# A decoder layer on one core: the opening's order, ScalarE in place of GpSimd for the context's normalisation, and five products of a cleared tile

## The edit

- TensorE's list begins with five products of `warm`, a 128 x 256 tile that VectorE clears as its first work. They write into bank 0, which the scores overwrite later.
- The key half of `Wkv` and `xs` are loaded by SyncE's queue behind the context; the value half by ScalarE's queue behind `cols`.
- The second copies of the rounded queries and keys move from VectorE to GpSimd (`sa_copies`); GpSimd starts on the weights' low part only after both splits.
- The context's normalisation moves from GpSimd to ScalarE (`ctx_ln`: x * rstd + shift), for which VectorE computes shift = -mean * rstd (`ctx_shift`). ScalarE also writes the unrounded `cX` (`ctx_hi`), so `ctx_low` is one subtraction.
- On ScalarE both `sa_hi` come ahead of the weights' rounding, and the copies of chunks are laced between the normalisation of batch 1, the rounding of the key weights and the padding of v.
- On VectorE the constants are rounded first, `sa_h(2)` comes ahead of `sa_low(0)`, the statistics of batch 1 and `ctx_low(0)` come after the maxima of round 0, `ctx_low(1)` after those of round 2.
- On TensorE the context of batch 0 is transposed after round 0, that of batch 1 after the first chunk of round 2. Chunks start after round 1, need only their own batch's `cTl`, and follow the rounds as 0, 3, 3, 3, 3, 4 in place of 0, 0, 3, 4, 4, 5. The first eight use banks 4, 6, 7; the others 5, 7, 4, 6.

```diff
+        warm = at("warm", 2 * P, F, o_kcl + 4 * KB)
...
+        V_BANKS = [4, 6, 7, 4, 6, 7, 4, 6] + [5, 7, 4, 6] * 2
...
             sp.dma_start(cx[:, :], d_ctx).then_inc(s_ldc, 16)
-            sp.dma_start(wkv[:, 1024:2048], d_wkv[:, 1024:2048]).then_inc(s_ldv, 16)
+            sp.dma_start(wkv[:, 0:1024], d_wkv[:, 0:1024]).then_inc(s_ldk, 16)
+            sp.dma_start(xs[:, :], d_x).then_inc(s_ldx, 16)
...
+            def sa_copies(b):
+
+                m = slice(32 * b, 32 * b + 32)
+                sq = a1.qs[:, :].rearrange("p (n r d) -> p n r d", r=4, d=HD)
+                sk = a1.ks[:, :].rearrange("p (n r d) -> p n r d", r=4, d=HD)
+                pool.wait_ge(s_kev, 2 * b + 1)
+                pool.tensor_copy(sq[:, m, 2, :], sq[:, m, 0, :]).then_inc(s_po, 1)
+                pool.wait_ge(s_kev, 2 * b + 2)
+                pool.tensor_copy(sk[:, m, 1, :], sk[:, m, 0, :]).then_inc(s_po, 1)
+
+            sa_copies(0)
+            sa_copies(1)
+            pool.wait_ge(a1.s_ksplit, 2)
             kv_low(s_vhi, 1024, s_vlo)
-            mv = st[:, 0:32].rearrange("p (t c) -> p t c", c=2)
-            for b in range(B):
-                pool.wait_ge(s_crs, b + 1)
-                for t in range(4 * b, 4 * b + 4):
-                    pool.tensor_scalar(cx[:, P * t:P * t + P], cx[:, P * t:P * t + P], mv[:, t, 0:1],
-                                       st[:, 32 + t:33 + t], ALU.subtract, ALU.mult).then_inc(s_cln, 1)
+            pool.wait_ge(s_cTl, 2)
             kv_low(s_khi, 0, s_klo)
...
+            pe.wait_ge(s_dv, 1)
+            for n in range(5):
+                pe.matmul(bank(0, 0, 2 * P), warm[:, 0:P], warm[:, :], start=True, stop=True)
             pe.wait_ge(s_ldA, 16)
...
-            for r, m in enumerate((0, 0, 3, 4, 4, 5)):
+            for r, m in enumerate((0, 3, 3, 3, 3, 4)):
                 pe_scores(pe, a1, r)
-                if r == 1:
+                if r == 0:
                     ctx_transposes(0)
-                    ctx_transposes(1)
-                for _ in range(m):
+                for k in range(m):
                     v_chunk(vn)
                     vn += 1
+                    if r == 2 and k == 0:
+                        ctx_transposes(1)
...
             act.dma_start(cols[:, :], d_cols).then_inc(s_ldc, 16)
-            act.dma_start(wkv[:, 0:1024], d_wkv[:, 0:1024]).then_inc(s_ldk, 16)
-            act.dma_start(xs[:, :], d_x).then_inc(s_ldx, 16)
+            act.dma_start(wkv[:, 1024:2048], d_wkv[:, 1024:2048]).then_inc(s_ldv, 16)
...
+            def ctx_ln(b):
+                act.wait_ge(s_cst, 2 * b + 2)
+                for t in range(4 * b, 4 * b + 4):
+                    A.activation(cx[:, P * t:P * t + P], cx[:, P * t:P * t + P], ACT.Identity,
+                                 bias=st[:, 48 + t:49 + t], scale=st[:, 32 + t:33 + t]).then_inc(s_cln, 1)
+
+            def ctx_hi(b):
                 act.wait_ge(s_cT, b + 1)
                 A.activation(cTh[:, SC * b:SC * b + SC], bank(4 + b), ACT.Identity, bias=cols[:, C_B1:C_B1 + 1],
                              scale=cols[:, C_G1:C_G1 + 1]).then_inc(s_cTh, 1)
+                if b == 1:
+                    act.wait_ge(s_cTl, 1)
+                A.activation(cX[:, :], bank(4 + b), ACT.Identity, bias=cols[:, C_B1:C_B1 + 1],
+                             scale=cols[:, C_G1:C_G1 + 1]).then_inc(s_cTh, 1)
...
+            sa_hi(0)
+            sa_hi(1)
+            act.wait_ge(s_ldv, 16)
+            A.activation(wkvh[:, 1024:2048], wkv[:, 1024:2048], ACT.Copy).then_inc(s_vhi, 1)
+            ctx_rstd(0)
+            sa_qst(0)
+            sa_qst(1)
+            ctx_ln(0)
+            ctx_hi(0)
+            ctx_rstd(1)
+            for n in range(3):
+                v_out(n)
+            ctx_ln(1)
+            v_out(3)
+            ctx_hi(1)
+            for n in range(4, 8):
+                v_out(n)
...
+            def ctx_shift(b):
+
+                dve.wait_ge(s_crs, b + 1)
+                V.scalar_tensor_tensor(out=st[:, 48 + 4 * b:52 + 4 * b], in0=mv[:, 4 * b:4 * b + 4, 0], scalar=-1.0,
+                                       in1=st[:, 32 + 4 * b:36 + 4 * b], op0=ALU.mult,
+                                       op1=ALU.mult).then_inc(s_cst, 1)
...
             def ctx_low(b):
-                dve.wait_ge(s_cTh, b + 1)
-                if b == 1:
-                    dve.wait_ge(s_cTl, 1)
-                n = v(V.tensor_scalar(cX[:, :], bank(4 + b), cols[:, C_G1:C_G1 + 1], cols[:, C_B1:C_B1 + 1],
-                                      ALU.mult, ALU.add))
-                need(n)
+                dve.wait_ge(s_cTh, 2 * b + 2)
...
-            dve.wait_ge(s_ldA, 16)
-            sa_h(0)
+            v(V.memset(warm[:, :], 0.0))
             dve.wait_ge(s_const, 3)
             V.tensor_copy(cR[:, 0:P], ident[:, :]).then_inc(s_constR, 1)
             V.tensor_copy(cR[:, P:3 * P], cS[:, :]).then_inc(s_constR, 1)
+            dve.wait_ge(s_ldA, 16)
+            sa_h(0)
             sa_h(1)
+            sa_h(2)
             sa_low(0)
-            sa_h(2)
             sa_h(3)
+            dve.wait_ge(s_ldc, 32)
+            ctx_stats(0)
             sa_low(1)
...
-            dve.wait_ge(s_ldc, 32)
-            ctx_stats(0)
             k_stack_ev(a1, 0, 2)
-            ctx_stats(1)
+            ctx_shift(0)
             k_stack_ev(a1, 1, 6)
             for r in range(6):
                 dve_max(dve, a1, r, v, need)
+                if r == 0:
+                    ctx_stats(1)
+                    ctx_low(0)
                 if r == 1:
-                    ctx_low(0)
+                    ctx_shift(1)
+                if r == 2:
                     ctx_low(1)
```

More of the change, by code:

```diff
@@ L248, in decoder_layer, with v_bank_before @@
             ("v", 4), ("v", 6)] + [("v", 2 * n + 1) for n in range(4)]
+        V_BANKS = [4, 6, 7, 4, 6, 7, 4, 6] + [5, 7, 4, 6] * 2
+        def v_bank_before(n):
+            return max((m for m in range(n) if V_BANKS[m] == V_BANKS[n]), default=None)
         block = ctx.enter_context(nc.Block())
@@ L375, in _ @@
                     pool.memset(a2.vp[:, :], 0.0).then_inc(s_po, 1)
-                    pool.wait_ge(s_po, 2)
+                    pool.wait_ge(s_po, 6)
                     pool.memset(a2.vp[:, :].rearrange("p (n c) -> p n c", c=32)[:, :, HD:HD + 1],
@@ L424, in pe_stacks @@
             pe.wait_ge(a.s_qsplit, b + 1)
+            if a is a1:
+                pe.wait_ge(s_po, 2 * b + 2)
             q_transposes(pe, a, b, bq, a.s_T)
             pe.wait_ge(a.s_ksplit, b + 1 if a is a1 else 2 * b + 2)
+            if a is a1:
+                pe.wait_ge(s_po, 2 * b + 3)
             for g in range(kg):
@@ L1288, in ctx_rstd @@
             def ctx_rstd(b):
-                act.wait_ge(s_cst, b + 1)
+                act.wait_ge(s_cst, 2 * b + 1)
                 rstd(st[:, 32 + 4 * b:36 + 4 * b], mv[:, 4 * b:4 * b + 4, 1], 1.0, e5).then_inc(s_crs, 1)
@@ L1296, in sa_qst @@
                              ACT.Copy).then_inc(a1.s_q_ev, 1)
-            sa_hi(0)
-            act.wait_ge(s_ldv, 16)
-            A.activation(wkvh[:, 1024:2048], wkv[:, 1024:2048], ACT.Copy).then_inc(s_vhi, 1)
-            sa_hi(1)
-            sa_qst(0)
-            ctx_rstd(0)
-            ctx_rstd(1)
-            sa_qst(1)
-            for b in range(B):
+            def ctx_ln(b):
[4 more added lines that the diff above has]
+            def ctx_hi(b):
                 act.wait_ge(s_cT, b + 1)
@@ L1309, in _, with v_out @@
                              scale=cols[:, C_G1:C_G1 + 1]).then_inc(s_cTh, 1)
+                if b == 1:
+                    act.wait_ge(s_cTl, 1)
+                A.activation(cX[:, :], bank(4 + b), ACT.Identity, bias=cols[:, C_B1:C_B1 + 1],
+                             scale=cols[:, C_G1:C_G1 + 1]).then_inc(s_cTh, 1)
+            def v_out(n):
+                t, half = n // 2, n % 2
+                act.wait_ge(s_vch, n + 1)
+                A.activation(vc[:, 1024 * t + 512 * half:1024 * t + 512 * half + 512], bank(V_BANKS[n]),
+                             ACT.Copy).then_inc(s_vev, 1)
+            sa_hi(0)
[15 more added lines that the diff above has]
+                v_out(n)
             act.wait_ge(s_ldk, 16)
             A.activation(wkvh[:, 0:1024], wkv[:, 0:1024], ACT.Copy).then_inc(s_khi, 1)
+            for n in range(8, 12):
+                v_out(n)
             act.wait_ge(s_zero, 3)
@@ L1314, in _ @@
                          ACT.Copy).then_inc(a1.s_vp, 1)
-            for n in range(16):
-                t, half = n // 2, n % 2
-                act.wait_ge(s_vch, n + 1)
-                A.activation(vc[:, 1024 * t + 512 * half:1024 * t + 512 * half + 512], bank(4 + n % 4),
-                             ACT.Copy).then_inc(s_vev, 1)
+            for n in range(12, 16):
+                v_out(n)
             act_maxrows(act, a1, 0, 4)
@@ L1797, in ln_stats @@
             def ln_stats(k, src, t0=0, t1=NT):
-                dve.wait_ge(s_st, k) if k else dve.wait_ge(s_cst, 2)
```

(1 more changed line is left out.)

21 lines of the change are left out of this document (9 added, 12 removed).

## The computation

```python
def decoder(x, ctx_1024):            # x (2, 256, 128), ctx (2, 512, 128), float32
    a = causal_attention(x @ W1 + b1)            # 16 heads of 8, W1 128 x 384
    x = layernorm(x + a @ Wp + bp)
    xn = layer_norm(ctx, g1, b1)                 # the context
    ln = layer_norm(x, g2, b2)                   # the latents
    q = ln @ Wq                                  # 16 heads of 64
    k, v = split(concat([xn, ln], 1) @ Wkv)      # Wkv 128 x 2048: k and v of 1024 each
    x = layernorm(x + softmax(q k^T / 8) v @ Wout)
    return layernorm(x + ffn(x))                 # grouped attention, gate, 8 experts, top 1
```

## Where the time went without the edit

| what | us |
|---|---|
| median of three timed runs | 353.95 (353.24 to 354.13) |
| the profiled execution | 354.14 |
| its span, first to last instruction | 352.1 |
| TensorE busy | 304.8 (87%) |
| VectorE busy | 238.2 (68%) |
| ScalarE busy | 193.5 (55%) |
| GpSimd busy | 152.7 (43%) |

### Profiler output for the unedited kernel

How to read it: one execution, slowest core, us unless ns; L and a number is a source line. 1 busy time by engine, 2 the same in 40 slices (tenths; PEclk the granted TensorE clock), 3 DMA queues, 4 the chain that set the end, 5 groups by cost and what they waited for, 6 DMA issues and landing times.

```text
span 352.1 us, 7683 instructions
## 1 busy us (share of the span) xinstructions
PE 304.8 (87%) x3072; PEld 240.0 (68%) x3072; DVE 238.2 (68%) x439; ACT 193.5 (55%) x431; POOL 152.7 (43%) x142
## 2 busy tenths in 40 slices
PE   3776999998998999999999999875697779889882
PEld 2554767766677989898988888864465556666661
DVE  1886553579777898988588789448438563773746
ACT  1442558767756777787478889332721742244130
POOL 4352000000036899989767787078390034005200
PEclk9986999999999999999999999999969999977998
DMA  7300000000000000028000000000000000000000
GB/s 272 145 0 2 0 3 0 3 2 0 0 2 0 4 5 2 2 69 358 2 2 4 2 2 2 3 5 0 0 2 0 0 2 0 0 2 0 0 17 16
DMA packets 1923, 8.16 MB, mean 23 GB/s; under 512 B 344, under 2 KB 600, under 8 KB 1632
## 3 DMA queue, kind: packets, MB, share of 16 engines
q1 hardware_dynamic: 1456, 6.88, 5.1%
q10 hardware_dynamic: 432, 0.79, 0.7%
HBM read 7.41 MB, written 0.26 MB: 22 GB/s over the span
## 4 chain that ended last, share of the span: by engine, by line
PE 67%; DVE 15%; ACT 9%; issue 4%; DMA 2%; POOL 2%; POOLq 1%; SPq 0%; DVEq 0%; ACTq 0%
PE ps L974 12%; PE ps L870 9%; PE ps L857 6%; DVE stats L618 4%; PE ps L859 4%; PE ps L660 3%; PE ps L563 3%; PE ps L1162 3%; ACT ga_pt L596 3%; PE ps L662 3%; PE ps L661 3%; DMA wkv_raw<-d_wkv 2%; PE ps L1116 2%; PE ps L415 2%; PE ps L994 2%
## 5 line engine op out<-in xcount | busy, mean ns | idle before, releaser
L342 POOL TENSOR_TENSOR probs<-probs,rc 128x768 f32<-128x768 f32 x62 | 89.6, 1467 | 93.8 <-DVE rc L1896 93.6
L1881 DVE TENSOR_REDUCE negmax<-ps 128x1 f32<-128x768 f32 x64 | 59.0, 954 | 17.0 <-PE ps L859 16.7
L1417 ACT ACTIVATE probs<-ps,negmax 128x768 f32<-128x768 f32 x64 | 57.2, 898 | 19.8 <-DVE negmax L1881 19.6
L870 PE MATMUL ps<-ident,probs 64*128 64x64 f32 x768 | 58.7, 225 | 0.9 <-DVE probsT L1890 0.9
L870 PEld LDWEIGHTS ps<-ident,probs 64*128 64x128 f32 x768 | 53.0, 138 | 3.7 <-issue 1.3
L1890 DVE COPY probsT<-ps 128x512 f32<-128x512 f32 x56 | 36.2, 681 | 3.8 <-PE ps L870 3.8
L396 POOL TENSOR_TENSOR xm_lo<-mask_rows,h2T_lo 128x512 fp32r<-128x512 f32 x8 | 14.0, 1756 | 50.6 <-ACT mask_rows L1563 50.6
L974 PE MATMUL ps<-probsT,vc 128*64 128x128 f32 x512 | 35.0, 279 | 0.5 <-ACT ot L1449 0.5
L618 DVE TENSOR_REDUCE stats<-ps 128x4 f32<-128x1024 f32 (+1 forms) x24 | 28.2, 1217 | 10.6 <-PE ps L460 8.4
L857 PE MATMUL ps<-kc_hi,q_hi 64*128 64x512 f32 x64 | 31.2, 488 | 1.3 <-ACT probs L1417 1.3
L974 PEld LDWEIGHTS ps<-probsT,vc 128*64 128x64 f32 x512 | 27.3, 136 | 5.5 <-issue 1.4
(11 more groups left out here) (275 smaller groups left out, 760.0 us busy)
## 6 DMA issues: line engine op xcount, KB each, us to landing
w_raw<-d_we SPq DMA_DIRECT2D x1, 2048.0 KB, 9.0
w_raw<-d_we SPq DMA_DIRECT2D x1, 1024.0 KB, 11.0
wA<-d_a SPq DMA_DIRECT2D x1, 768.0 KB, 4.5
wG<-d_g SPq DMA_DIRECT2D x1, 556.0 KB, 11.8
wkv_raw<-d_wkv ACTq DMA_DIRECT2D x1, 512.0 KB, 7.6
ctx_tok<-d_ctx SPq DMA_DIRECT2D x1, 512.0 KB, 7.0
wkv_raw<-d_wkv SPq DMA_DIRECT2D x1, 512.0 KB, 8.7
xq_w<-d_wq SPq DMA_DIRECT2D x1, 512.0 KB, 9.6
```

Source lines behind the costliest of these rows:

```text
L342: pool.tensor_tensor(p, p, rc[:, k:k + 1].to_broadcast([P, KT * P]), ALU.mult).then_inc(s_done, 1)
L870: return pe.transpose(out, pr[rows, (slot * KT + kt) * P:(slot * KT + kt + 1) * P], ident[rows, rows])
L1417: A.activation(pr[:, slot * 768:slot * 768 + 768], ps[:, 2 * u:2 * u + 2, :].rearrange("p a b -> p (a b)")[:, 0:768], ACT.Exp, bias=negmax ...
L1881: V.tensor_reduce(negmax[:, k:k + 1], ps[:, 2 * u:2 * u + 2, :].rearrange("p a b -> p (a b)")[:, 0:768], X, ALU.max, negate=True).then_inc ...
```

## Forecast, written ahead of the run

VectorE's chain up to 25.4 us, a 3.34 us hole, then TensorE from 29.75 bound it. Max rows' transposes start at 38.7, not 48.26: 9.5 off 354.14 leaves 344.6, the runs' median lay 0.2 lower, so 344.5; range 342.8 to 347.8.

## Measured

The edit saved 3.0% of the run time.

| | before | changed |
|---|---|---|
| median of the timed runs, us | 353.73 (353.24 to 354.13, 4 runs) | 342.71 (342.16 to 344.88, 4 runs) |
| the profiled execution, us | 354.14, span 352.1 | 342.16, span 340.4 |
| transposes of the max rows start, us | 48.26 | 39.94 |
| from there to the end of the span, us | 303.84 | 300.46 |

The ratio is 0.970, 95% interval 0.9656 to 0.9745. In a later session the changed kernel had 342.19 (five runs) against 353.59 (0.9683, 0.9655 to 0.9711). So it is 11 us faster, where 9.5 were forecast. The median lies 0.1 us under the stated low end of 342.8; the ratio times the 353.95 that the forecast started from is 343.3.

A forecast was written before the change was run, and what follows sets the result against it.

The forecast's parts named there:

- The products: TensorE's start: five products of the cleared tile raise the clock early, qkv products end at 8.2, not 10.4; worth about 1.0.
- The split: Self-attention, half 0: two VectorE subtractions and two GpSimd copies follow one another, 1.65 us, from 8.5 to 10.15.
- The shift: VectorE's ctx_shift(0) is held by GpSimd's wkv_lo until 15.25; without that hold the whole chain is 1.3 earlier.
- ScalarE's normalisation: Batch 0's context on ScalarE: four operations of about 0.31 take 1.24 us, from 15.45 to 16.7.
- The cover: ScalarE's context work ends at 19.1, VectorE wants the result only at 20.1: 1.0 us to spare.
- I take it that the clock holds.: TensorE from 16.4 to 20.8, some 2.0 us of work in 4.4: no fall of the clock, called close.
- rival 1: TensorE's clock falls near 19 to 20, slowing chunks 0 to 2 and scores 2; 1.9 to 2.4 lost, 346.7; chance 0.20.
- The rule on transposes: Skill says transposes don't bring the full clock, so it would be lost from 8.2 to 14.6; the forecast followed the trace instead.
- Rival 2: Clock falls while TensorE only transposes; maxima 0 end 2.1 late, first chunks low too, 1.6 more; 348.2; chance 0.09.
- The earlier ctx_low(0) is worth most.: Before the first chunk: earlier ctx_low(0), and maxima 2 no longer behind both ctx_low and wkv_lo; 8.9 gained at that chunk.
- The tail: Everything behind the max rows' transposes takes as long as before; 0.06 for late low-clock stretches falling otherwise.
- the thin place: TensorE from 16.4 to 20.8: only four transposes and the scores of round 1, some 2.0 us of work in 4.4.

The follow-up runs named there:

- the fillers: The changed kernel with four more products of the cleared tile on TensorE, around the first context transposes and the scores of round 1; 340.94 us, ratio 0.9686.
- the old middle: Changed kernel with both batches transposed and both ctx_low done after round 1, chunks 0, 0, 3, 4, 4, 5, batch 1's statistics earlier; 345.65 us, ratio 0.9819.
- the freed shift: Changed kernel with GpSimd starting the value weights' low part only after batch 0's shift; 342.12 us, ratio 0.9705; with the fillers 340.67 us, ratio 0.9653.
- moving one piece alone: Changed kernel with value chunks following the rounds as 0, 0, 3, 4, 4, 5 again, batch 1's context transposed behind the third; 351.56 us, ratio 0.9901.

## Afterwards

### Why the prediction was right, and where it wasn't

**Direction, mechanism and size of the opening.** Right in the main: the lists' new order brings the first chunk and all behind it forward; 8.3 us in the first pair of traces (9.3 in the second) where 9.5 were summed. That the forecast 344.5 comes within 1.8 of 342.71 is partly luck: two misses in the opening and one behind it cancel in part.

**The products.** Right: the clock rose in time for all four qkv products (2.85 us for eight records; I had 0.45 us of them low), worth 1.5 us of the opening where 1.0 was given, and nothing to be seen in the kernel before.

**The split.** Too long by 1.05 us: I had all of GpSimd's copies and VectorE's subtractions of half 0 one behind the other, 1.65 us, until 10.15. They span 1.22 us and are over by 9.7. Their records overlap: 0.43 and 0.62 on VectorE and 0.65 and 0.59 on GpSimd, where one alone took 0.40 to 0.42; whether a longer record ran slower or waited at its start, the trace doesn't tell. With half 1 there was hardly a hold (0.55 and 0.41).

**The shift.** The hold came (1.44 us), but the sentence that without it the whole chain is 1.3 earlier was wrong, and against my own numbers: the scores of round 0 stood at 16.4 in the sum, 0.2 before the maxima. It measured 0.2 at the maxima and 0.3 at the max rows.

**ScalarE's normalisation.** Four operations took 1.65, not 1.24: each took 0.48, started 0.39 apart. My 0.31 came from operations without a scale and a bias per partition; the earlier trace rows have 0.78 with them and 0.60 without for 512 columns, and that difference of 0.18 was missing. The cover held for batch 0, at 0.6 in place of 1.0 (`ctxT_f` ended at 18.13, VectorE took it up at 18.63). What the title suggests, and the sum left open, isn't so: with GpSimd in ScalarE's place the opening is no longer (38.67), and with the fillers 0.9 us shorter.

**"I take it that the clock holds."** This step failed. The clock fell at 18.4, and the fillers gave back 1.8 us: rival 1, to which I had given 0.20. My only ground was that 2.0 us of work in 4.4 are denser than 1.33 in 3.4. The measured stretch had 1.78 in 3.40, denser than either, and the clock fell all the same, where 1.54 in 3.40 had been followed by no fall in the earlier trace rows. So the busy share of one other stretch was no ground for a forecast.

**The rule on transposes.** In the changed kernel TensorE did nothing but transposes from 8.3 to 13.2, and the clock was 1.00 over 8.3 to 15.0, with 1.06 us for eight of them at 9.29 and at 11.52. Rival 2 didn't happen. The kernel before with the five products shows more:

```profile
10.41 1.06 PE L416 MATMUL ps<-ident,sa_qs 128*128 128x128 f32 x8 [1.32 <-DVE sa_qs L1739]
...
15.32 1.94 PE L416 MATMUL ps<-ident,sa_qs 128*128 128x128 f32 x8 [2.97 <-DVE sa_qs L1739]
17.05 1.72 PE L430 MATMUL ps<-ident,sa_ks 128*128 128x128 f32 x8
18.53 1.17 PE L452 MATMUL ps<-const_r 128*128 128x512 f32 x4
```

```profile
14.00:16.00 2.00, 0.68 (x4) 0.71 (x5) 2.00 (x8) 0.00 (x0) 0.35 (x1) 0.76 0.00 0
16.00:18.00 2.00, 2.00 (x11) 2.00 (x11) 2.00 (x9) 0.50 (x2) 0.90 (x2) 0.50 0.00 0
18.00:20.00 2.00, 2.00 (x21) 1.56 (x23) 1.79 (x7) 1.33 (x3) 2.00 (x3) 0.89 0.00 0
```

The clock there was at 0.50 from 15.0 to 18.4 and rose while TensorE had done nothing but transposes since 9.1; the first other product starts at 18.53. The Trainium skill (TensorE: Matmul & The Clock Gate, Part 4), by which transposes don't count as busy in the way matmuls do and don't bring the full clock, isn't borne out by that trace; the measurement decides. But my reading of the earlier trace rows, that transposes held the clock, said more than one profile can. In this run and in the second profile of the kernel before it fell in the gap between the two groups of transposes (at 15.0) or 0.6 us into the second group (at 15.6), with gaps of 2.97 and 2.62 us in which TensorE was idle; in the first profile the gap was 1.94 and the clock stayed. So a fall there, as in rival 2, does happen in the old order. No run separates the idle time from the kind of work before it.

**"The earlier ctx_low(0) is worth most."** Right at the first chunk, where the middle gives 5.5 of the 10.3 us (24.90 to 19.43), wrong for the opening as a whole: the old middle in the new opening costs 0.8 us there, or 2.6 against the kernel whose clock is held. What the middle gains at the first chunk is mostly lost to the low clock over the chunks and to rounds that wait on VectorE.

**The tail.** Forecast as unchanged, with 0.06 for other low stretches. It came out 3.4 us shorter in the first profiles and 3.0 in the second, and the medians (11.0 and 11.4 apart) leave 2 to 3 for it beside an opening of 8.3 to 9.3. Shown: the same code takes 300.3 to 304.0 us across kernels, mostly more where more of it is at the low clock. Not shown: that the clock is the cause, and why the changed kernel's tail is at the short end.

In the one session that had them side by side, the changed kernel had 342.19, with the fillers and the freed shift 340.67, and with the fillers and the normalisation on GpSimd 340.15.

### What to carry to other kernels

Price the clock with the work that stands where it falls. Here a low stretch of 6.9 us over three chunks cost 1.8 us of the opening, and one of 3.4 us over lighter work, ended before the first chunk, came with an opening only 0.8 longer although the first chunk started 5.5 later. A few products of a cleared tile in the thin place can pay. A hold of one engine by another counts only as far as no third engine is late at the same place, so set both times side by side before calling it a loss. When lists are cut to one another by hand, moving one piece alone can cost far more than the piece (6.5 us here), which says little on what the piece was worth. And an opening read from one profile is worth as much as the places of its low stretches: profile the kernel before twice before a difference of 1 us is put down to an edit.

### What the runs showed that I had not expected

Products of a cleared tile raise and hold the clock as others do: five of them ahead of the qkv products brought these to 2.85 us from 5.49, and with four more the clock was 1.00 from 15.0 to 38.1, where without them it was 0.51 from 18.4 to 25.3. VectorE's and GpSimd's operations of 256 columns, started 0.03 us apart, have records of 0.43 and 0.65 us that overlap, while the 128x4 shift that started 0.97 us into GpSimd's 2.39 us ended with it; GpSimd copied in the one case and subtracted in the other, and no run tells whether that or the size makes the difference. The kernel before spread over 3.7 us in one session (351.53 to 355.22), the changed kernel over 0.5 in another (341.99 to 342.47), though over 2.7 in the first (342.16 to 344.88).
